# One Softplus operation for a four-step softplus, and the D u term moved from TensorE to VectorE

## The edit

The softplus becomes one ScalarE activation that reads the PSUM bank and writes `delta`. Its function lies in another table set than Exp and Ln: the set is loaded by hand ahead of the first sequence's four, automatically ahead of the later ones, and the set for Exp and Ln is loaded again after the fourth of each sequence. The diagonal of D and its matmuls go; VectorE adds D u to the product of state 0 of each channel tile in place, and TensorE waits for that before it starts the sum. The placement tables of all engines and the assignment of the two spare PSUM banks are new.

```diff
@@ scalar
                     if j == ET - 1:
-                        nc.scalar.preload_act_table_set(LN_EXP)
+                        nc.scalar.preload_act_table_set(LN_EXP if b else SOFTPLUS)
...
                 elif kind == "dt":
-                    act.wait_ge(dt_capped, k + 1)
-                    nc.scalar.activation(work[:, j], work[:, j], ACT.Exp).then_inc(dt_exp, 1)
-                    act.wait_ge(dt_exp, k + 1)
-                    nc.scalar.activation(work[:, j], work[:, j], ACT.Ln, bias=1.0).then_inc(dt_ln, 1)
+                    act.wait_ge(dt_done, k + 1)
+                    nc.scalar.activation(delta[:, b % 2, j], bank_of[kind, b, j][:], ACT.Softplus,
+                                         bias=b_dt[:, j:j + 1]).then_inc(delta_ready, 1)
+                    if j == ET - 1:
+                        nc.scalar.preload_act_table_set(LN_EXP)
@@ vector
-                elif kind == "dt":
-                    dve.wait_ge(dt_done, k + 1)
-                    nc.vector.tensor_scalar(work[:, j], bank_of[kind, b, j][:], b_dt[:, j:j + 1], SOFTPLUS_LINEAR,
-                                            ALU.add, ALU.min).then_inc(dt_capped, 1)
...
-                elif kind == "soft":
-                    dve.wait_ge(dt_ln, k + 1)
-                    nc.vector.scalar_tensor_tensor(out=delta[:, b % 2, j], in0=bank_of["dt", b, j][:],
-                                                   scalar=b_dt[:, j:j + 1], in1=work[:, j], op0=ALU.add,
-                                                   op1=ALU.max).then_inc(delta_ready, 1)
+                elif kind == "skip":
+                    i = UB * b + j
+                    dve.wait_ge(multiplied, i + 1)
+                    nc.vector.scalar_tensor_tensor(out=prod[:, i % SPR], in0=u[:, j], scalar=d_skip[:, j:j + 1],
+                                                   in1=prod[:, i % SPR], op0=ALU.mult, op1=ALU.add).then_inc(u_used, 1)
...
-            for e in range(ET):
-                nc.vector.tensor_scalar(d_diag[:, e], ident[:], d_skip[:, e:e + 1], None, ALU.mult).then_inc(
-                    d_ready, 1)
@@ tensor
-            def start_sums(b, e):
-                if b == 0:
-                    pe.wait_ge(d_ready, ET)
-                    pe.wait_ge(dut_ready, e + 1)
-                else:
-                    pe.wait_ge(x1_ready, ET * (b - 1) + e + 1)
-                for t in range(TT):
-                    last = nc.tensor.matmul(acc[e][:, t * P:(t + 1) * P], u[:, e, t * P:(t + 1) * P], d_diag[:, e],
-                                            start=(t == 0), stop=False, skip_group_check=True)
-                last.then_inc(u_used, 1)
-
             def add(k):
                 b, n, e = unit_of(k)
                 if n == 0:
-                    start_sums(b, e)
+                    if b == 0:
+                        pe.wait_ge(dut_ready, e + 1)
+                    else:
+                        pe.wait_ge(x1_ready, ET * (b - 1) + e + 1)
+                    pe.wait_ge(u_used, ET * b + e + 1)
                 pe.wait_ge(multiplied, k + 1)
```

The placements of the stages concerned, as unit numbers counted from the start of each sequence's 64 units (an entry for each of the four sequences; the other tables move as well):

```diff
 ACT_AT
-dt=(-4, -3, -1, 0)            dt=(-10.99, -10.98, -6.99, -3)   dt=(-10, -8, -6, -1)           dt=(-11, -10.99, -6, -5.99)
+dt=(-7, -6, -5, -4)           dt=(-8, -7.99, -7.98, -7.97)     dt=(-6, -5.99, -5.98, -5.97)   dt=(-1, -0.99, -0.98, -0.97)
 DVE_AT
+skip=(3, 3.01, 3.02, 3.03)    skip=(1, 1.03, 2.05, 4.01)       skip=(1, 1.03, 4, 4.01)        skip=(0.06, 5, 5.01, 5.02)
```

More of the change, by code:

```diff
@@ L13 @@
 SILU = "silu_and_others"
+SOFTPLUS = "softplus"
 LN_EPS = 1e-5
-SOFTPLUS_LINEAR = 30.0
 PE_AT = [
[L25 to L40, removed]
@@ new lines @@
+    dict(conv=(-21, -20, -19, -18, -17, -16, -15, -14), xproj=(-13, -12, -10, -9), dt=(-7, -6, -4, -3), brow=(-5,),
+         dut=(-2, 3.5, 3.51, 3.53), bt=(-1,), zt=(38.5, 39.5, 39.51, 42.5), x1t=(66, 66.5, 66.51, 67.52),
+         wmean=(67.55, 67.56, 67.57, 67.58),
+         ffn=(68.5, 68.51, 68.52, 68.53, 70.5, 70.51, 70.52, 70.53, 73.01, 73.02, 73.03, 73.04, 79.5, 79.51, 84.5, 100)),
+    dict(conv=(-75, -72, -62.5, -62.49, -60.48, -60.46, -28.5, -28.49), xproj=(-21.49, -21.48, -21.47, -11.5),
+         dt=(-10.5, -10.49, -8, -7.99), dut=(-7.5, -6.5, -5.5, -4.5), bt=(-3.5,), zt=(37.5, 55.52, 56, 56.01),
+         x1t=(66, 66.5, 66.51, 67.5),
+         ffn=(80.5, 80.51, 80.52, 80.53, 85.5, 85.51, 85.52, 93.5, 99.5, 99.51, 99.52, 106.5, 114.5, 114.51, 114.52, 114.53)),
@@ new lines @@
+    dict(conv=(-71.98, -71.97, -60.5, -60.49, -60.47, -60.46, -60, -59.99), xproj=(-55, -32.5, -19, -18.99),
+         bt=(-18,), dt=(-17.5, -10.5, -8.5, -8.49), dut=(-6.5, -6.49, -5.5, -5), zt=(51, 51.01, 52.5, 52.51),
+         x1t=(66.5, 66.51, 66.52, 68.5),
+         ffn=(69, 69.01, 69.02, 69.03, 69.04, 82.5, 82.51, 88.5, 101, 101.01, 101.02, 101.03, 101.04, 127.5, 128.5, 130.5)),
+    dict(conv=(-58, -50.5, -18, -17.99, -17.98, -17.97, -16.5, -16.49), xproj=(-10, -9.99, -9.98, -9.97),
+         dt=(-9, -8.99, -7, -6.99), dut=(-6.98, -6.5, -4.5, -4.49), bt=(-4,), zt=(58, 59.5, 61, 62),
+         x1t=(67.5, 67.51, 67.53, 67.56),
+         ffn=(67.52, 67.54, 67.55, 67.57, 67.58, 67.59, 67.6, 67.61, 67.62, 67.63, 67.64, 67.65, 67.66, 67.67, 67.68, 67.69)),
@@ L41 @@
 ]
 ACT_AT = [
[L43 to L57, removed]
+    dict(far=(-19, -17, -15), conv=(-18, -16, -13, -12), usilu=(-14, -11, -10, -9), xproj=(-8,), dt=(-7, -6, -5, -4),
+         bt=(-3,), dut=(-2, 4, 5, 7),
+         row=(None, 8, 8.01, 8.02, 8.03, 12, 16, 20, 29, 32, 35.01, 39, 42.04, 47, 49, 52.01), zrstd=(20.01,),
+         zsilu=(42, 42.01, 42.02, 42.03), x1t=(64.03, 65, 66, 67.02), rstd=(78,)),
@@ new lines @@
+    dict(conv=(-65, -29, -28.98, -24.99), usilu=(-21.95, -21.94, -21.93, -21.92), zrstd=(-12,), xproj=(-11.98,),
+         dt=(-8, -7.99, -7.98, -7.97), dut=(-6, -5.98, -4, -3), bt=(-1,),
+         row=(0, 0.01, 0.02, 3, 14.01, 17, 20, 25, 29, 32, 36, 40, 45, 48, 53.01, 56),
+         zsilu=(10, 10.01, 10.03, 10.04), x1t=(65.03, 67, 68, 69.01), rstd=(101.01,)),
+    dict(conv=(-69.99, -60.99, -57, -53.98), usilu=(-53.95, -53.94, -53.93, -53.92), xproj=(-13,), bt=(-12,),
+         zrstd=(-11,), dt=(-6, -5.99, -5.98, -5.97), dut=(-2, -1.99, -1, 0),
+         row=(1, 1.01, 1.02, 5, 13, 17, 20, 25, 29, 32, 37, 39, 45, 50, 54.01, 56.06),
+         zsilu=(56, 56.01, 56.02, 56.03), x1t=(66.03, 66.04, 67, 70.01), rstd=(104.01,)),
@@ L58 @@
+    dict(conv=(-45, -11, -10, -9.98), usilu=(-7.96, -7.95, -7.93, -7.92), xproj=(-2,), dt=(-1, -0.99, -0.98, -0.97),
+         zrstd=(-0.96,), dut=(-0.95, -0.94, 0, 0.01), bt=(1,),
+         row=(2, 2.01, 2.02, 6, 13, 16, 20, 26, 28, 33, 35, 40, 40.02, 40.03, 45, 48),
          zsilu=(63, 63.01, 63.02, 63.03), x1t=(63.04, 63.05, 63.06, 63.07), rstd=(63.08,)),
@@ L60 @@
 DVE_AT = [
[L61 to L77, removed]
+    dict(tap=(-17, -16, -14, -12, -10, -9, -8, -7, -6), zstat=(-15, -13, -11, 6), bu=(-5, -4, -3, -2),
+         skip=(3, 3.01, 3.02, 3.03), zshift=(20,), zcopy=(37.01, 40, 40.01, 41), gate=(64, 64.02, 64.04, 65.01),
+         x1=(64.01, 64.03, 64.05, 65.02), stats=(65.04, 65.06, 65.08, 65.11), wmean=(66.01, 66.02, 66.03, 66.04),
+         ffn=(71, 71.01, 73, 100)),
@@ new lines @@
+    dict(tap=(-65, -64, -63, -33, -32, -31, -30.99, -30, -29, -28.99, -28, -27),
+         zstat=(-43.99, -43.98, -43.97, -43.96), zshift=(-14,), skip=(1, 1.03, 2.05, 4.01), zcopy=(51, 55, 56, 56.01),
+         gate=(64, 64.02, 64.04, 65.01), x1=(64.01, 64.03, 64.05, 65.02), stats=(65.04, 80, 84, 84.01),
+         ffn=(97, 108, 109, 114.01)),
+    dict(tap=(-71, -70, -69, -62.95, -62.93, -62.91, -62.9, -62.88, -62, -61.94, -61, -60),
+         zstat=(-19, -18.99, -18.98, -18.97), zshift=(-7,), skip=(1, 1.03, 4, 4.01), zcopy=(51, 51.01, 52, 52.01),
+         gate=(64, 64.02, 64.04, 66), x1=(64.01, 64.03, 64.05, 66.01), stats=(68, 98, 98.01, 98.02),
+         ffn=(99, 99.01, 101, 127.04)),
@@ L78 @@
+    dict(tap=(-50, -49, -45, -18, -17.99, -17.98, -17.97, -17, -16, -15.99, -15, -14),
+         zstat=(-9, -8.99, -8.98, -8.97), zshift=(-6,), skip=(0.06, 5, 5.01, 5.02), zcopy=(58, 59, 60, 61),
+         gate=(63, 63.02, 63.05, 63.07), x1=(63.01, 63.03, 63.06, 63.09), part=(63.08, 63.1, 63.11, 63.12),
+         stats=(63.13, 63.14, 63.15, 63.16), ffn=(63.17, 63.18, 63.19, 63.2)),
 ]
 POOL_AT = [
-    dict(tap=(-12, -11, -10), factor=(None, -9, 2, 15, 28, 38, 50, 59), du=(-8, -6, -4, -3), direct=(-7, -5, -2, -1),
-         bias=(71, 90, 90.01, 95)),
@@ L82 @@
-    dict(du=(-12, -11.99, -10, -8), bias=(74, 99, 99.01, 99.02)),
-    dict(du=(-16, -13, -10, -8), bias=(69, 98, 126, 126.01)),
-    dict(du=(-11, -10.99, -9, -8), bias=(63, 63.01, 63.02, 63.03, 63.04)),
+    dict(tap=(-12, -11, -10), factor=(None, -9, 3, 15, 27, 37, 49, 58), du=(-8, -3, -2, -1), direct=(-7, -6, -5, -4),
+         bias=(65, 65.01, 65.02, 65.03)),
+    dict(du=(-11, -10.99, -10.98, -10.97), bias=(76, 105, 105.01, 105.02)),
+    dict(du=(-11, -9, -8.99, -8.98), bias=(68, 96, 96.01, 96.02)),
@@ L85 @@
```

(16 more changed lines are left out.)

## What the kernel has to compute

```python
# b = 4 sequences, L = 512 steps, DI = 512 channels, NS = 16 states
u     = silu(conv(in_proj @ ctx) + conv_b)
x_dbl = einsum('ke,bel->bkl', x_proj_w, u)          # dt_lo, B, C
delta = softplus(einsum('er,brl->bel', dt_proj_w, dt_lo) + dt_proj_b)
A     = -exp(A_log)
# for every step, channel e and state n:
state = state * exp(delta * A) + (delta * u) * B
y     = sum_n state * C
y     = y + D[None, :, None] * u
x     = x + swapaxes(y * silu(layernorm(x)))
x     = x + (einsum('btd,rde->bte', layernorm(x), factors) / sqrt(8) + bias)
```

## Baseline

| | |
|---|---|
| median of 3 runs | 467.08 us (466.6 to 469.16) |
| profiled execution | 467.27 us, span of the profile 465.4 us |
| TensorE busy | 428.9 us, 92% |
| VectorE busy | 421.8 us, 91% |
| ScalarE busy | 406.1 us, 87% |
| GpSimd busy | 378.9 us, 81% |
| mean granted TensorE clock | 0.982 of full |

### Its profile

The page is one execution under the profiler, slowest core; times in us unless marked ns, Lnnn a source line. Parts: engine busy times, 40 slices in busy tenths (PEclk is TensorE's granted clock), DMA queues, the critical chain, the costliest instruction groups (busy, mean ns, idle before and its releaser), DMA issues.

```text
span 465.4 us, 7620 instructions
## 1 busy us (share of the span) xinstructions
PE 428.9 (92%) x2640; PEld 305.8 (66%) x2640; DVE 421.8 (91%) x487; ACT 406.1 (87%) x659; POOL 378.9 (81%) x307
## 2 busy tenths in 40 slices
PE   8896987879989999999999999999998999999997
PEld 3245766656777776676677766766576877777852
DVE  3589999999999998987999999999999999989982
ACT  4679999999899789999999878989999999999520
POOL 0379899879997599786996597997598799999961
PEclk9959999999999999999999999999989999999999
DMA  8785350551952001000057000012332000000012
GB/s 285 154 335 151 71 92 8 128 92 56 294 95 104 0 2 45 4 23 0 1 193 330 1 2 24 0 46 113 126 149 92 2 0 1 24 24 1 0 47 90
DMA packets 13494, 37.30 MB, mean 80 GB/s; under 512 B 1600, under 2 KB 1728, under 8 KB 11408
## 3 DMA queue, kind: packets, MB, share of 16 engines
q1 hardware_dynamic: 9184, 28.84, 16.5%
q0 software_dynamic: 3696, 7.34, 9.5%
q10 hardware_dynamic: 576, 0.64, 0.4%
HBM read 32.49 MB, written 4.33 MB: 79 GB/s over the span
## 4 chain that ended last, share of the span: by engine, by line
ACT 38%; PE 37%; DVE 8%; issue 5%; POOL 2%; DVEq 0%; ACTq 0%; POOLq 0%
ACT bx_t L516 17%; ACT decay L486 14%; PE dbu L728 12%; PE acc L749 9%; DVE state L609 5%; PE spare L823 5%; PE spare L767 2%; PE acc L823 2%; PE spare L790 2%; POOL prod L427 1%; PE spare L816 1%; PE acc L739 1%; ACT u L525 1%; ACT zs L541 1%; PE spare L775 1%
## 5 line engine op out<-in xcount | busy, mean ns | idle before, releaser
L427 POOL TENSOR_TENSOR prod<-state,c_row 128x512 f32<-128x512 f32 x256 | 323.7, 1358 | 45.7 <-DVE state L609 43.4
L609 DVE TENSOR_TENSOR_SCAN state<-decay,dbu 128x512 f32<-128x512 f32 x252 | 290.8, 1203 | 15.1 <-ACT decay L486 8.1
L486 ACT ACTIVATE decay<-delta,a_neg 128x512 f32<-128x512 f32 x256 | 168.7, 718 | 13.9 <-DVE state L609 13.7
L728 PE MATMUL dbu<-ident,bx_t 128*128 128x128 f32 x976 | 154.9, 282 | 16.1 <-DVE state L609 9.5
L749 PE MATMUL acc<-ident,prod 128*128 128x128 f32 x1024 | 156.7, 276 | 4.3 <-POOL prod L427 2.6
L516 ACT ACTIVATE bx_t<-du_t,bt 128x512 f32<-128x512 f32 x244 | 155.3, 715 | 1.1 <-PE dbu L728 0.8
L728 PEld LDWEIGHTS dbu<-ident,bx_t 128*128 128x128 f32 x976 | 109.3, 142 | 63.9 <-DVE state L609 33.3
L749 PEld LDWEIGHTS acc<-ident,prod 128*128 128x128 f32 x1024 | 120.1, 142 | 17.9 <-POOL prod L427 12.6
L823 PE MATMUL spare<-w_ffn,h_t 128*128 128x512 f32 x104 | 49.8, 595 | 0.6 <-DVE work L623 0.6
L443 POOL TENSOR_TENSOR work<-delta,u 128x512 f32<-128x512 f32 x16 | 21.3, 1341 | 7.9 <-DVE delta L653 7.9
L623 DVE SCALAR_TENSOR_TENSOR work<-spare,chan,work 128x511 f32<-128x511 f32 (+2 forms) x36 | 25.9, 730 | 0.4 <-ACT work L495 0.3
(11 more groups left out here) (86 smaller groups left out, 335.3 us busy)
## 6 DMA issues: line engine op xcount, KB each, us to landing
c_row<-c_scratch SPq DMA_DIRECT2D x16, 1024.0 KB, 6.7
w_ffn<-factors POOLq DMA_DIRECT2D x7, 1024.0 KB, 8.9
xin<-x SPq DMA_DIRECT2D x4, 1024.0 KB, 6.3
out<-xin SPq DMA_DIRECT2D x16, 256.0 KB, 2.0
ctx_t<-ctxT SPq DMA_DIRECT2D x3, 512.0 KB, 4.6
w_ffn<-factors SPq DMA_DIRECT2D x1, 1024.0 KB, 9.4
ctx_t<-ctxT ACTq DMA_DIRECT2D x2, 256.0 KB, 4.6
w_in<-winT SPq DMA_DIRECT2D x2, 256.0 KB, 4.2
```

The lines of the kernel that those rows point to most:

```text
L427: nc.gpsimd.tensor_tensor(prod[:, k % SPR], state[:, k % SST], c_row[:, n], ALU.mult).then_inc(multiplied, 1)
L486: nc.scalar.activation(decay[:, k % SDA], delta[:, b % 2, e], ACT.Exp, scale=a_neg[:, e, n:n + 1]).then_inc(decay_ready, 1)
L609: nc.vector.tensor_tensor_scan(state[:, k % SST], decay[:, k % SDA], bu[:, k] if k < ET else dbu[k % SDBU][:], 0.0, ALU.mult, ALU.add).the ...
L728: last = nc.tensor.transpose(dbu[k % SDBU][:, t * P:(t + 1) * P], row[:, t, e * P:(e + 1) * P], ident[:])
```

## On the chip

Slower: a run takes 3.6% more time than it did.

The kernel after takes 485.90 us, median of 4 runs (481.71 to 489.97); the kernel before took 467.05 us beside it (466.60 to 469.16). The ratio is 1.0365, 95% interval 1.0263 to 1.0467: slower. One of the four executions of the kernel after, 489.97 us, was in a slower state, and the ratio is over the other three: it stands for a loss of 17 us, where the medians of all executions are 19 us apart. The profiled execution of the kernel after took 481.71 us, its fastest; span 479.9 us.

The account below looks back on a forecast made before the run. No engine alone was taken to bound 40 to 440 us before; ScalarE would limit the steady part after. TensorE 6 us, VectorE 1 and the start 2 off, 2 back for waits: net 7, 460 us, range 452 to 467.

Parts of the forecast that it names:

- What leaves TensorE is worth about 0.4 of its busy time: Whole-span chain: TensorE holds 37% of it, so removing 128 diagonal matmuls, 16.9 us, takes 6 us off.
- VectorE has 11.8 us less to do, worth 1 us: VectorE: loses capping and maximum operations, 23.5 us, gains D u additions, 11.7 us; at 0.1, 1 us off the chain.
- The addition costs what the maximum cost, 0.73 us: VectorE: 16 additions of D u, of the same form as the maximum at 0.73 us, cost 11.7 us.
- 2 us for the waits of the additions: Sequence starts: additions wait for GpSimd's products, and the last sequence's softplus stands one unit ahead; 2 us taken back.
- Softplus at 0.63 to 0.75 us and seven loads of 1.283 us: ScalarE: loses Exp and Ln, 20.1 us; gains Softplus, 10 to 12, and loads, 9.0; within 1 us, the steady limit.
- 2 us gained at the start: Path to the first delta: four operations of 0.62 to 0.74 us become one of about 0.7 us; 2 us off.
- The placements were taken as neutral: All engines: the sum gave the new placement tables no term of their own.
- The strongest way to the other side: Sequence borders: ScalarE's 9 us of loads gate all engines, last sequence's late softplus stalls scans; 471 us; slower by over 0.5%: 0.12.

## Review

### Why the prediction was wrong

I forecast 460 us, a gain of 7; the change costs 19 us by the medians (485.90 for 467.05, ratio 1.0365). The main cause that could be isolated is the D u half: it puts 16 additions into the first 8 units of each sequence, where VectorE has next to no time left. Alone, on the old placements, it makes the kernel slower by 4.3% (488.49 us, interval of the ratio 1.035 to 1.051), 20 us. The Softplus half alone costs 13 us (481.47 us), and both on nearly the old placements 30 us (497.03 us). The new placements make good 11 of these 30.

- **"What leaves TensorE is worth about 0.4 of its busy time", 6 us for the 16.9 us of diagonal matmuls.** This step failed. It took a share of the chain over the whole span, and the matmuls stood only in the first units of each sequence. In the kernel before, VectorE is busy for 98% of those 8 units at each of the last three sequences (54.27 of 55.3 us); TensorE's 4.2 us a sequence lay under that. With D u moved alone, every one of these stretches became longer, not shorter. Nor did the 16.9 us leave TensorE as busy time: it fell by 1.1 us (427.8 for 428.9), since other matmuls took longer. The transposes into `dbu` took 160.4 us for 154.9 and the sums of the products 159.4 for 156.7, with the clock at its lower level for 45 us in place of 17.
- **VectorE has 11.8 us less to do, worth 1 us.** Right as a balance of the span, wrong by place, and that decided the time. The 32 softplus operations leave other stretches; the 16 additions arrive in the first 8 units of the sequences, where VectorE is full. D u alone lost 3.2, 6.7, 6.1 and 5.5 us in the first 8 units of the four sequences and nothing elsewhere, 21.1 us.
- **The addition costs what the maximum cost, 0.73 us.** Mis-sized: it took 1.13 us on average, 18.1 us for 16. The maximum had one operand in PSUM and took 0.72 to 0.75 us each time, beside GpSimd too; the addition has both in SBUF. Where no GpSimd operation overlapped, it took 0.74 to 0.75 us; beside one it took up to 1.77 us, or GpSimd's product took 1.70 us in place of 1.28. VectorE so ended at 5.2 us less, not 11.8 (416.6 for 421.8 us).
- **2 us for the waits of the additions.** Far too low. In the first 8 units of the last three sequences D u alone gave VectorE 11.5 us more work and lengthened the stretches by 18.2 us. VectorE stood up to 1.8 us for a product, TensorE then 3.45 us for a scan, and its granted clock was 0.81 to 0.86 where it had been 1.00. With the four additions spread over scans 2 to 5 the whole took the same (488.66 us), now with VectorE busy for 69.02 of 70.6 us there: 14.8 us more work, 15.3 us more time. So the price is VectorE's work in these stretches more than the waits.
- **Softplus at 0.63 to 0.75 us and seven loads of 1.283 us leave ScalarE within 1 us of where it was, and make it the limit.** The prices were right: 0.69 us, seven loads, and ScalarE at 407.6 us for 406.1. It did not become the limit: from 40 to 440 us it is busy for 92% where it was 94%. And that the exchange is neutral for the time doesn't follow: Softplus alone on the old placements, its stages drawn together to need two loads, took 481.47 us, 2.6% more, all of it in the stretches that hold those stages. By the Trainium skill (ScalarE: Activation LUTs, section "Table sets: the hidden batching unit") functions of one set should be done together before switching. Every trace with Softplus shows the 1.283 us for each switch. With the stages drawn together so, ScalarE stood up to 4.63 us for their inputs; how much of the 2.6% the grouping costs, no run separates.
- **2 us gained at the start.** The number came true: the first scan began at 30.2 us for 32.3. The reason given, a shorter path to the first delta, is not enough for it. With Softplus alone on the old placements the first scan began at 32.4 us, and with the old operations on the new placements at 33.8 us, so the gain needs both, and in part it was luck. By unit 8 it was lost again.
- **The placements were taken as neutral.** They aren't. Both operations on nearly the old placements took 497.03 us, so the new ones make good 11 us of a loss of 30. They also fit these operations alone: with the diagonal back on TensorE and all else of the kernel after, it took 498.64 us, 13 us more. So D u on VectorE costs 20 us in one order and saves 13 in the other, and the 19 us of the whole can't be split into shares that hold for both. What the profiled execution shows is where they are: 21.2 us in the first 8 units of the four sequences (11.1 us of it, for the most part work moved there, come back by unit 128), 13.8 us in the two places where stages are bunched (units 16 to 24 and 224 to 232), 2.1 us gained at the start and the rest gained between.
- **Left open:** whether a table exists on which both operations pay, and whether the additions cost less outside the first 8 units of a sequence. Three local repairs missed: spreading one bunch of statistics gained 3.2 us there and nothing that shows in all (487.47 us); taking the preparation of the third sequence out of the first 8 units of the second shortened these by 5.3 us and cost 23 us in all (508.90 us); spreading the final matmuls shortened them by 2.5 us and cost 8 us in all (494.02 us).

The strongest way to the other side that I named, 471 us by ScalarE's loads and the late softplus of the last sequence, was not it either: in the kernel after, that sequence's first 8 units cost 3.7 us, and Softplus alone on the old placements lost nothing in the first 8 units of any sequence.

### What to carry to other kernels

Where four engines work in fixed orders at some 90% each, price a moved operation in the stretch where it leaves and in the stretch where it arrives, by the busy time of each engine there, and never by a share of the whole span. In this kernel a saving on TensorE under a full VectorE brought nothing, and work put on the full VectorE cost its own time (14.8 us of work, 15.3 us of time) or more (11.5 and 18.2 us). Price the operation where it will stand, beside what runs there: 0.73 us elsewhere was 1.13 us here. The placements fitted the operations they came with, so a change of both is to be measured together, and no local repair is to be trusted before it has run. And compare stretches of single traces with care: the same instructions took 11.6 us in one and 16.9 us in another.

### What the runs showed of the hardware

**VectorE and GpSimd hold each other up.** In the kernel after, while the first sequence begins, four products and four additions of D u overlap (timeline):

```profile
35.30 7.70 POOL L421 TENSOR_TENSOR prod<-state,c_row 128x512 f32<-128x512 f32 x4
...
38.48 5.72 DVE L645 SCALAR_TENSOR_TENSOR prod<-u,chan,prod 128x512 f32<-128x512 f32 x4
```

That is 1.93 us a product and 1.43 us an addition; over the whole kernel (durations in ns, least, median, most):

```profile
L421 POOL TENSOR_TENSOR prod<-state,c_row x256: 1259/1282/2185, 35.3 to 458.2; 128x512 f32<-128x512 f32 x128
```

```profile
L645 DVE SCALAR_TENSOR_TENSOR prod<-u,chan,prod x16: 725/745/1765, 38.5 to 379.4; 128x512 f32<-128x512 f32 x16
```

The same holds for the first four scans, whose inputs both lie in SBUF: 1.84 us on average, where the 252 scans that read PSUM take 1.20 us, and none over 1.22 us. In the kernel before, the maximum, which read PSUM, took 0.72 to 0.75 us, whether a GpSimd operation overlapped it or not. The Trainium skill (SBUF — State Buffer, section "Who interferes with whom") says that a VectorE instruction with two SBUF inputs contends with a GpSimd instruction that reads SBUF, since its second input comes through the read interface that both share. These rows agree. The wait stands in the duration of the instruction and not in the idle time before it, so the idle column ("0.0" for the additions) hides it.

**TensorE's clock falls when TensorE is left waiting.** In the trace before it was at the lower level for 17 us in all, in the trace after for 45 us; one such stretch began while TensorE sat idle for 6.05 us, from 67.5 to 73.6 us. The slower kernels mostly had more of it (58 us with both operations on the old placements, 78 us with the old operations on the new), though not in the order of their times: 38 us with the statistics spread, which was no faster than the kernel after. By the Trainium skill (TensorE: Matmul & The Clock Gate, section "HAM oscillation — how this bites in real kernels") TensorE goes back to its low clock when it waits between bursts, and begins the next one so; the trace agrees, with 1.12 us for 0.66 behind that gap. Eight units with 6.8 us at the lower level took 5.3 us more than the same instructions at full clock, but the waits differ too; what time the clock alone costs, no run here shows.
